# Attention row maxima: computed half a group ahead, turned once per query block, with paired narrow tiles and masks first

## The edit

The 40 tiles of a group become 34 visits: two narrow tiles share one visit, with their columns side by side in the banks. In a visit with diagonal tiles the masks of all four heads are written first, then the scores are added over them, with the unmasked columns as a matmul of their own. Visits run 17 ahead: 17 visits of group 0 stand before the loop, and each group of the loop holds the last 17 of its own and the first 17 of the next. The maxima of each of the four query blocks are joined, transposed and stored by themselves, two steps after the last visit of the block, with a wait of TensorE for VectorE's copy of the transposed row. The query stack is laid out by blocks, and its load is split by head to match. Two value half tiles follow each visit ahead of the loop, where one followed each unit.

```diff
-    TURN = STEPS - 3
...
-    units = [tile for s in range(STEPS) for tile in early_in[s] + late_in[s]]
-    assert sorted(units) == tiles
-    number = {tile: n for n, tile in enumerate(units)}
+    visits, complete = [], {}
+    for b in range(NB):
+        t = TPB * b
+        visits += [[(t + i, u, BANK, 0)] for u in range(b) for i in range(TPB)]
+        visits.append([(t + 3, b, BANK, 0)])
+        visits.append([(t + 2, b, 3 * P, 0), (t, b, P, 3 * P)])
+        if b % 2 == 0:
+            visits.append([(t + 1, b, 2 * P, 0), (t + TPB + 1, b + 1, 2 * P, 2 * P)])
+        complete[b] = len(visits) - 1
+    VISITS = len(visits)
+    assert sorted((t, u) for parts in visits for t, u, _, _ in parts) == [
+        (t, u) for t in range(NT) for u in range(t // TPB + 1)]
+
+
+    LEAD = 17
+    visit_in, turn_in = {}, {}
+    for v in range(LEAD, VISITS):
+        visit_in[v - LEAD] = (0, v)
+    for v in range(LEAD):
+        visit_in[STEPS - LEAD + v] = (1, v)
+    for b in range(NB):
+        s = next(s for s in range(STEPS) if visit_in.get(s, (0, 0))[1] == complete[b]) + 2
+        turn_in[s] = (visit_in[s - 2][0], b)
...
-        MAXES, NEGMAX = sb("maxes", [P, REP, NT, NB]), sb("negmax", [P, P])
-        MROW = sb("mrow", [NT * REP, P], F16)
+        MAXES, NEGMAX = sb("maxes", [P, 2, NB, REP, TPB, NB]), sb("negmax", [P, TPB * REP])
+        MROW = sb("mrow", [TPB * REP, P], F16)
...
-            def store_maxima(g):
-                sp.wait_ge(row_written, g + 1)
-                sp.dma_start(Q[STACK:STACK + 1, g % 2].rearrange("o h (t q) -> o (h t) q", q=P),
+            def store_maxima(g, b):
+                sp.wait_ge(row_written, NB * g + b + 1)
+                sp.dma_start(Q[STACK:STACK + 1, g % 2, b].rearrange("o h (t q) -> o (h t) q", q=P),
                              MROW[:, :]).then_inc(max_stored, 16)
...
-            def unit(g, tile):
-                t, u = tile
-                n, buf = number[tile], g % 2
-                w = unit_width(tile)
-                diag = u == t // TPB
+            def visit(g, v):
+                buf, parts = g % 2, visits[v]
+                diagonal = [(t, u, w, at) for t, u, w, at in parts if u == t // TPB]
+
+                def buffer_free(half):
+                    if g or v:
+                        pe.wait_ge(maxed, 2 * (VISITS * g + v) - 1 + half)
+
+
+                for half in range(2) if diagonal else ():
+                    buffer_free(half)
+                    for h in (2 * half, 2 * half + 1):
+                        for i, (t, u, w, at) in enumerate(diagonal):
+                            nc.tensor.matmul(S1[:, h, at + w - P:at + w], identb[:], causal[:],
+                                             start=(i == 0), stop=False)
                 for half in range(2):
-                    if g or n:
-                        pe.wait_ge(maxed, 2 * (UNITS * g + n) - 1 + half)
+                    if not diagonal:
+                        buffer_free(half)
                     for h in (2 * half, 2 * half + 1):
                         rows = slice(h * HD, (h + 1) * HD)
-                        last = nc.tensor.matmul(S1[:, h, 0:w], QH[rows, buf, t * P:(t + 1) * P],
-                                                KH[rows, buf, u * BANK:u * BANK + w], start=True, stop=not diag)
-                    if diag:
-                        for h in (2 * half, 2 * half + 1):
-                            last = nc.tensor.matmul(S1[:, h, w - P:w], identb[:], causal[:], start=False, stop=True)
+                        for i, (t, u, w, at) in enumerate(diagonal):
+                            query, key = QH[rows, buf, t * P:(t + 1) * P], KH[rows, buf, u * BANK:u * BANK + w]
+                            last = nc.tensor.matmul(S1[:, h, at + w - P:at + w], query, key[:, w - P:w],
+                                                    start=False, stop=(i == len(diagonal) - 1))
+                        for t, u, w, at in parts:
+                            query, key = QH[rows, buf, t * P:(t + 1) * P], KH[rows, buf, u * BANK:u * BANK + w]
+                            free = w - P if diagonal else w
+                            if free:
+                                last = nc.tensor.matmul(S1[:, h, at:at + free], query, key[:, 0:free],
+                                                        start=True, stop=True)
                     last.then_inc(unit_done, 1)
 
-            def turn_maxima(g):
-                pe.wait_ge(max_done, g + 1)
-                nc.tensor.transpose(S1[:, 0, 0:P], NEGMAX[:, :], ident[:]).then_inc(turn_done, 1)
+            def turn_maxima(g, b):
+                n = NB * g + b
+                pe.wait_ge(max_done, n + 1)
+                if complete[b] + 1 < VISITS:
+                    pe.wait_ge(maxed, 2 * (VISITS * g + complete[b] + 1) + 1)
+                nc.tensor.transpose(S1[0:TPB * REP, 0, 0:P], NEGMAX[:, :], ident[:]).then_inc(turn_done, 1)
+
+            def after_turn(g, b):
+                pe.wait_ge(row_written, NB * g + b + 1)
...
-                    if c is not None:
+                    if c is None:
+                        pe.wait_ge(exp_done, REP * (STEPS * g + a + 1))
+                    else:
                         pe.wait_ge(added, 2 * (len(pairs) * g + pairs.index((a, c))) + half + 1)
...
             pe.wait_ge(heads_loaded[0], 80)
-            for tile in units:
-                unit(0, tile)
-                if halves:
+            for v in range(LEAD):
+                for b in range(NB):
+                    if v == complete[b] + 2:
+                        turn_maxima(0, b)
+                        after_turn(0, b)
+                visit(0, v)
+                for _ in range(min(2, len(halves))):
...
 
             for g in range(GROUPS):
                 more = g + 1 < GROUPS
-                pe.wait_ge(stack_loaded[g % 2], 96 * (g // 2 + 1))
-                pe.wait_ge(max_stored, 16 * (g + 1))
+                pe.wait_ge(stack_loaded[g % 2], 48 * (REP + 1) * (g // 2 + 1))
                 if more:
                     pe.wait_ge(heads_loaded[(g + 1) % 2], 80 * ((g + 1) // 2 + 1))
                 for s in range(STEPS):
+                    for b in range(NB):
+                        if s == first_of[b]:
+                            pe.wait_ge(max_stored, 16 * (NB * g + b + 1))
+                    ahead, v = visit_in.get(s, (GROUPS, 0))
+                    turned = turn_in.get(s)
+                    if turned and g + turned[0] < GROUPS:
+                        turned = (g + turned[0], turned[1])
+                    else:
+                        turned = None
                     scores(g, s, (0, 1))
                     if s:
                         products(g, s - 1)
                     elif g:
                         products(g - 1, STEPS - 1)
-                    if more:
-                        for tile in early_in[s]:
-                            unit(g + 1, tile)
+                    if turned:
+                        turn_maxima(*turned)
                     scores(g, s, (2, 3))
-                    if more:
-                        for tile in late_in[s]:
-                            unit(g + 1, tile)
-                        if s == TURN:
-                            turn_maxima(g + 1)
+                    if turned:
+                        after_turn(*turned)
+                    if g + ahead < GROUPS:
+                        visit(g + ahead, v)
                     if g:
...
-            def unit(g, tile):
-                t, u = tile
-                n = UNITS * g + number[tile]
+            def visit(g, v):
                 for half in range(2):
-                    dve.wait_ge(unit_done, 2 * n + half + 1)
                     heads = slice(2 * half, 2 * half + 2)
-                    nc.vector.tensor_reduce(MAXES[:, heads, t, u], S1[:, heads, 0:unit_width(tile)],
-                                            AX.X, ALU.max).then_inc(maxed, 1)
-
-            def join_maxima(g):
-                dve.wait_ge(maxed, 2 * UNITS * (g + 1))
-                if g:
-                    dve.wait_ge(turn_done, g)
-                nc.vector.tensor_reduce(NEGMAX[:, 0:NT * REP], MAXES[:].rearrange("p h t u -> p (h t) u"),
+                    dve.wait_ge(unit_done, 2 * (VISITS * g + v) + half + 1)
+                    for t, u, w, at in visits[v]:
+                        last = nc.vector.tensor_reduce(MAXES[:, g % 2, t // TPB, heads, t % TPB, u],
+                                                       S1[:, heads, at:at + w], AX.X, ALU.max)
+                    last.then_inc(maxed, 1)
+
+            def join_maxima(g, b):
+                n = NB * g + b
+                dve.wait_ge(maxed, 2 * (VISITS * g + complete[b] + 1))
+                if n:
+                    dve.wait_ge(turn_done, n)
+                nc.vector.tensor_reduce(NEGMAX[:, :], MAXES[:, g % 2, b, :, :, 0:b + 1]
+                                        .rearrange("p h t u -> p (h t) u"),
```

(129 more changed lines are left out.)

## What the kernel has to compute

```python
q = jnp.dot(x, Wq).reshape(b, t, H, HD).transpose(0, 2, 1, 3)
kv = jnp.dot(x, Wkv).reshape(b, t, G, 2, HD).transpose(2, 3, 0, 1, 4)
scores = jnp.einsum('bhqd,bhkd->bhqk', q, k)
causal = jnp.triu(jnp.ones((t, t), dtype=bool), 1)
scores = jnp.where(causal[None, None], -jnp.inf, scores)
weights = jax.nn.softmax(scores * (1.0 / HD ** 0.5), axis=-1)
ctx = jnp.einsum('bhqk,bhkd->bhqd', weights, v)
...
x = x + _layernorm(_L0_attn_ref(_layernorm(x, axis=-1), ...), axis=-1)
x = x + _layernorm(_L0_ffn_ref(_layernorm(x, axis=-1), ...), axis=-1)
```

## Where the time went without the edit

| what | value |
|---|---|
| profiled execution | 2999.23 us, span 2997.6 us |
| TensorE (PE) busy over the span | 2863.8 us (96%) |
| VectorE (DVE) busy | 1275.0 us (43%) |
| ScalarE (ACT) busy | 896.9 us (30%) |
| GpSimd (POOL) busy | 969.7 us (32%) |
| reduction to maxima, line 602, DVE | 640 times, 648.7 us, mean 1059 ns |
| cheap scores, line 456, PE | 1280 times, first at 266.8 us |
| value products, line 519, PE | the last begins at 322.0 us |
| full scores, line 475, PE | 1280 times, 360.1 to 1307.7 us |
| transposes of the maxima, line 465, PE | 8 times, median 277 ns, 357.0 to 1197.1 us |

### One profiled run, no edit

The page is one execution under the profiler, slowest core; times in us unless marked ns, Lnnn a source line. Parts: engine busy times, 40 slices in busy tenths (PEclk is TensorE's granted clock), DMA queues, the critical chain, the costliest instruction groups (busy, mean ns, idle before and its releaser), DMA issues. The chain is left out here.

```text
span 2997.6 us, 43157 instructions
## 1 busy us (share of the span) xinstructions
PE 2863.8 (96%) x17688; PEld 1233.8 (41%) x17688; DVE 1275.0 (43%) x1579; ACT 896.9 (30%) x1599; POOL 969.7 (32%) x553
## 2 busy tenths in 40 slices
PE   6999799999999999989959999999999998999998
PEld 3445333333333333224434444444444444444443
DVE  5334877777877877125642232232233220001001
ACT  3111166666666666740111111121111110000000
POOL 0000066766767667742222222222222221001001
PEclk9999799999999999999979999999999999999999
DMA  4222101011011010022221111111111113223320
GB/s 163 79 74 76 41 1 42 2 42 42 1 42 33 10 28 1 1 78 95 101 56 39 39 45 42 42 41 40 42 42 45 39 34 114 66 66 93 104 66 28
DMA packets 146158, 152.58 MB, mean 51 GB/s; under 512 B 44912, under 2 KB 121200, under 8 KB 146032
## 3 DMA queue, kind: packets, MB, share of 16 engines
q1 hardware_dynamic: 146032, 150.78, 16.7%
HBM read 100.80 MB, written 49.81 MB: 50 GB/s over the span
## 5 line engine op out<-in xcount | busy, mean ns | idle before, releaser
L681 POOL TENSOR_TENSOR c_prob<-c_prob 128x1024 f32<-128x1024 f32 (+1 forms) x288 | 605.1, 2121 | 583.0 <-ACT c_prob L585 579.9
L602 DVE TENSOR_REDUCE c_maxes<-c_s 128x2 f32<-128x1024 f32 (+3 forms) x640 | 648.7, 1059 | 219.8 <-PE c_s L456 113.6
L585 ACT ACTIVATE c_prob<-c_s 128x512 f32<-128x512 f32 (+1 forms) x1152 | 598.0, 571 | 371.8 <-PE c_s L475 187.9
L475 PE MATMUL c_s<-c_q,c_k 97*128 97x512 f16 (+3 forms) x1280 | 365.4, 353 | 8.2 <-DMA c_q<-c_mrow 2.7
L1086 DVE SCALAR_TENSOR_TENSOR e_h<-e_up,e_silu 128x512 f32<-128x512 f32 (+1 forms) x88 | 60.8, 691 | 579.8 <-PE e_up L1048 579.8
L490 PE MATMUL c_ctx<-c_prob,v_sb 128*32 128x512 f32 (+3 forms) x2560 | 294.1, 540 | 0.5 <-ACT c_c L574 0.5
L1135 POOL TENSOR_TENSOR e_hl<-e_h,e_hh 128x512 f16<-128x512 f32 (+1 forms) x88 | 101.9, 1158 | 588.8 <-ACT e_hh L1109 588.8
L1046 PE MATMUL e_gp<-x_hi,e_w_hi 128*128 128x512 f16 (+1 forms) x704 | 267.7, 380 | 2.5 <-DVE e_w_lo L1076 2.5
L1047 PE MATMUL e_gp<-x_lo,e_w_hi 128*128 128x512 f16 (+1 forms) x704 | 267.7, 380 | 0.0
L1048 PE MATMUL e_gp<-x_hi,e_w_lo 128*128 128x512 f16 (+1 forms) x704 | 267.6, 380 | 0.0
L1047 PE MATMUL e_up<-x_lo,e_w_hi 128*128 128x512 f16 (+1 forms) x704 | 266.9, 379 | 0.0
(11 more groups left out here) (141 smaller groups left out, 3212.2 us busy)
## 6 DMA issues: line engine op xcount, KB each, us to landing
h_hi<-e_hh SPq DMA_DIRECT2D x84, 128.0 KB, 1.7
h_lo<-e_hl SPq DMA_DIRECT2D x84, 128.0 KB, 1.8
f_h_hi<-h_hi SPq DMA_DIRECT2D x7, 1344.0 KB, 8.5
f_h_lo<-h_lo SPq DMA_DIRECT2D x7, 1344.0 KB, 6.9
b_x<-L_attn_x SPq DMA_DIRECT2D x16, 512.0 KB, 6.5
c_q<-qk_hi SPq DMA_DIRECT2D x16, 512.0 KB, 6.9
d_x<-L_attn_x SPq DMA_DIRECT2D x16, 512.0 KB, 5.1
x_dram<-d_x SPq DMA_DIRECT2D x16, 512.0 KB, 2.6
```

The lines of the kernel that those rows point to most:

```text
L475: last = nc.tensor.matmul(S2[:, h % 2, at:at + w], K[:, g % 2, k * P:(k + 1) * P], Q[:, g % 2, h, b * BANK + q:b * BANK + q + w], start=Tr ...
L585: nc.scalar.activation(prob(g, s, 0, w)[:, h, :], S2[:, h % 2, 0:w], ACT.Exp, scale=exp_scale).then_inc(exp_done, 1)
L602: nc.vector.tensor_reduce(MAXES[:, heads, t, u], S1[:, heads, 0:unit_width(tile)], AX.X, ALU.max).then_inc(maxed, 1)
L681: return nc.gpsimd.tensor_tensor(one, one, two, ALU.add)
```

## Expected

The prediction took VectorE to set the pace in the opening and TensorE to be full in the loop. It summed 3004 - 38 (opening) - 25 (loop) + 8 (last group) to about 2949 us, range 2922 to 2985.

## Timing with the edit

New time over old: 0.978, so faster.

The changed kernel takes 2938.34 us (median of four runs, 2934.89 to 2938.82) against 3004.02 us for the kernel before (2999.08 to 3007.24): a ratio of 0.978, 95% interval [0.9768, 0.9793]. The two profiled executions took 2938.82 and 2999.23 us, with spans of 2937.0 and 2997.6 us; the traces thus explain 60.6 us, and the profiled run of before was one of its quickest.

A forecast was written before the change was run, and what follows sets the result against it.

The forecast's parts named there:

- The opening: Before the loop VectorE's reductions set the pace; with 17 of 34 visits there, 93 us become about 55: minus 38 us.
- The loop: TensorE is full there; cheaper diagonal visits less added turns net minus 3 to 4 us a group, about 25 us in all.
- The time that diagonal tiles hold TensorE: In the loop, 16 tiles at about 1.0 us become ten visits at 0.65 or 0.85 us: minus some 8 us a group.
- three added turns: In each loop group, TensorE waiting for VectorE's copy of the row takes back 3 to 4 us.
- The last group: About 17 us shorter than the others before, it now holds half of its visits and two turns: plus 8 us.
- The far side: Each of 30 loop turns stops TensorE about 3.4 us, 102 us in all, giving about 3076 us; slower by over 0.2%: 0.04.

## Afterwards

### Why the prediction was right

The kernel became 65.7 us faster, 3004.02 to 2938.34 us; 2949 us were forecast, with a range of 2922 to 2985. The main cause is that half of the reductions to maxima of the first group no longer stand ahead of the loop, where VectorE alone sets the time once the value products are done: that is 40 of the 60.6 us by which the traces differ. The second is the order of the masks: written first, they let the scores of all four heads go through TensorE in one pass instead of two and spare it two changes of shape in each diagonal visit.

- **The opening, forecast at minus 38 us, was minus 40.** The first full score came at 320.15 us in place of 360.15. The reading was that VectorE's reductions set the pace there, with TensorE idling at half clock at the end. That holds for the end alone: earlier, from 280 to 290 us, TensorE was busy for 9.78 us of 10 and VectorE for 6.54. From the last value product to the first full score it was 38.2 us before and is 10.4 us now. A kernel with 13 more visits ahead of the loop had its first full score 33.9 us later, 2.6 us a visit, which is two reductions of 1.2 us and little more; a plain visit holds TensorE for 0.33 us in the loop, so it is not TensorE's work that counts there. Nor are the value half tiles, now two after each visit: with 30 of the 34 visits ahead the first full score still came at 354.06 us. The stretch from the first visit on, forecast to shrink from 93 to 55 us, shrank to 50.0, but it began 3.4 us later; why stays open. By the granted clock TensorE still falls to the lower of its two levels, 1.2 GHz, at the end of the opening, after it had run out of value products: 0.68 from 310 to 320 us and 0.50 from there to 326 us.
- **The loop, forecast at minus 3 to 4 us a group, was minus 3.75.** Seven groups give 26.7 us. The size was right, but as the sum of two terms that were each sized too high; that they cancelled is luck. The time that diagonal tiles hold TensorE was to fall by some 8 us a group and fell by 6.06 (14.05 to 7.99), because the narrow tiles of before were cheaper than the 1.0 us assumed for all 16: 0.66 us with 128 columns, 0.88 with 384. With the masks put behind the scores again, and nothing else undone, the period rose from 116.61 to 121.16 us and the kernel took 2975.81 us, so without this order the loop gains nothing. The forecast had the saving as two changes of shape for each tile. The rows show one more part: the scores of two heads held TensorE for 0.32 us, as long as those of four, so that masks between the pairs cost a second pass. Of the 0.43 us that a tile of full width saves, 0.30 are in the scores and 0.13 in the masks. With 0.13 us for the one change that the masks are spared, an estimate for the scores is 0.13 for their change and 0.17 for the pass.
- The Trainium skill, page "TensorEngine Tiling (Array Packing)", section Key Properties, states that changing the tiling mode drains TensorE. The trace is in line with it: the four masks of such a tile held TensorE for 0.44 us in two runs and for 0.31 us in one, with one change less.
- **What took part of it back was not what the prediction named.** It put 3 to 4 us a group on the three added turns (a turn is the transposing and copying of a block's maxima). 2.3 us were taken back, but doing each of the 30 turns in the loop a second time cost 4 us in all, 0.5 us a group. And with 30 visits ahead of the loop instead of 17, and the same four turns a group, the period was 114.28 us, so that the loop gained 6.08 us, as much as the diagonal tiles give. The larger part of the loss lies at the start of a group, where a turn, two pair visits and pieces of two inversions (of the softmax sums) come to VectorE together. Its normalised block is late, GpSimd stands 8.62 us for it, and TensorE's sums wait 1.65 us for GpSimd. With step 4 left free of a visit instead of step 17 the period fell by 1.4 us, to 115.21, and the kernel to 2927.99 us. The other 0.9 us stay open.
- **The last group, forecast at plus 8 us, was plus 6.9** (102.99 to 109.91 us). With only 4 of its visits beside it, it took 104.85 us. That it was about 17 us shorter than the others before is right by the reads of the context (120.36 and 102.99 us); the two stretches that the prediction named for it, 120.20 and 111.80 us, begin and end elsewhere in a group and differ by 8.4.
- **The far side did not come.** That each turn stops TensorE for a whole unfinished visit, 3.4 us, is ruled out by the doubled turns: 30 of those would have cost about 100 us, not 4.

### What to carry to other kernels

Work that one engine must finish before a pipeline starts costs its full length on that engine; moving half of it to the end, where that engine stood idle, costs there only what it takes of the engine that binds (here 40 us against 6.9). Where small matmuls of two shapes alternate, count the changes of shape and group the matmuls by shape, and keep together the narrow ones that go side by side (here two heads took 0.32 us, and so did four). When a wait is taken out, look at what its absence lets run together: with GpSimd cutting the context one pair later, TensorE no longer waited 1.65 us a group for its sums, but 1.6 us came back as a wait for VectorE, one of whose instructions had slowed (2941.18 us, nothing won). A step without a visit at the place where VectorE was crowded did win time (2927.99 us).

### What the runs showed of the hardware

VectorE's multiplication of two tiles in SBUF, 128x512 in 32 bits, takes 0.68 us at the median. In the kernel in which GpSimd cuts the context one pair later it took 2.69 us when it started at 691.92 us within two GpSimd additions that ran from 689.39 to 694.06 us; it ended at 694.61. In the changed kernel one took 1.78 us, from 699.70 us on, beside additions that ended at 700.93. The Trainium skill, page "SBUF — State Buffer", section "SBUF: two separate sides", states that the port pair that VectorE and GpSimd share is an exclusive lock for a whole instruction, taken also by a VectorE operation with two inputs in SBUF against a GpSimd operation that reads SBUF. The trace agrees, since both times the instruction ended 0.55 us after the addition did, somewhat less than its own length.

Scores with 32 rows and 512 columns held TensorE for 0.32 us by the distance between starts, for two heads as for four (1085.40 to 1085.72 and 1089.61 to 1089.93 us of the trace before, at a granted clock of 1.00).
